# Second layer of a two-layer block: two chains of tokens in step, changed to two chains half a layer apart

### Which function is being tuned?

```
h = einsum("blv,dv->bld", x, Win) + bin
def body(h, p):                                  # four times
    y = silu(layernorm(h, l1w, l1b))
    y = sconv(y, phazor, last_conv)              # a decaying complex recurrence over the tokens
    h = h + y * scl                              # end of the phase half
    y = layernorm(h, l2w, l2b)
    y = silu(einsum("blf", y, w1) + b1)
    h = h + einsum("bld", y, w2) + b2            # end of the feed-forward half
h = layernorm(h, lnl_w, lnl_b)
x = x + einsum(h, Wout) + bout + einsum(x, W * mask)
```

### What does the change do?

In layer 1 the four sequences are again two chains of two sequences (x = 0 and x = 1), but chain 1 starts half a layer later. In each of seven steps one chain (m) is in its feed-forward half and the other (p) in its phase half; on every engine the instructions of m stand ahead of those of p, with two exceptions on VectorE (the phase products stand ahead of the hidden products) and one on ScalarE. Step 0 has chain 0 alone, the last step finishes chain 1 alone.

The residual stream is no longer kept in SBUF and centered by a matmul: it stays in PSUM (bank 7 or 0), kept centered because the weights that add to it are centered beforehand (`center_columns`, `csc`); `carry` puts the centered value back by a matmul with the identity. Each tile of the masked linear map gives one step's filler. Part of the setup of layer 1 (the normalized first four token tiles, their transposes, bias products) is put into the end of layer 0's last round. Two places in layer 0 also change: the loads of feed-forward tiles 16 and 17 are issued ahead of the store that waits for `dt_dve`, and in the first round of the scan stage (d = 0) the first gate's tanh stands ahead of the first decay on ScalarE, and its VectorE product right after the first silu.

Cut to its core (SP, POOL, ACT, DVE and PE parts in this order):

```diff
+            ffn_loads(16, 0)
+            ffn_loads(17, 1)
             sp.wait_ge(S["dt_dve"], DT_LINKS)
             cs_v = d_cs.rearrange("p (b t) -> p b t", b=BATCH)
             sp.dma_start(cs_d[:, :, 128:SPAN], cs_v).then_inc(S["cs_stored"], 16)
             sp.dma_start(cs_d[:, :, 0:128], d_c2).then_inc(S["cs_stored"], 16)
-            for n in range(8, FT):
+            for n in range(9, FT):
...
+            def power(x, n):
+                pool.wait_ge(C[x]["ve_done"], n + 1)
+                nc.gpsimd.tensor_tensor(lstat[:, 2 + x, :], lstat[:, x, :], minus_half.to_broadcast([128, 4]), ALU.pow).then_inc(C[x]["rs_ready"], 1)
+
             power_rows(4, 6, 2)
+            power(0, 0)
             power_rows(6, 8, 3)
-
-            def power(n):
-                for s in range(2):
-                    pool.wait_ge(S["ve_done"], 2 * n + s + 1)
-                    nc.gpsimd.tensor_tensor(lstat[:, 2 + s, :], lstat[:, s, :], minus_half.to_broadcast([128, 4]), ALU.pow).then_inc(S["rs_ready"], 1)
-
-            for l in range(DEPTH):
-                power(2 * l)
-                power(2 * l + 1)
-                if l == 0:
-                    pool.wait_ge(S["bt_ready"], 1)
-                for j in (2 * l, 2 * l + 1):
-                    pool.wait_ge(S["lin_added"], j + 1)
-                    nc.gpsimd.tensor_tensor(total[:, j, :], total[:, j, :], bias_o[:], ALU.add).then_inc(S["bias_added"], 1)
-            power(2 * DEPTH)
+            for t in range(1, 2 * DEPTH + 2):
+                first = t % 2
+                if t < 2 * DEPTH:
+                    power(1 - first, t - 1 + first)
+                    power(first, t - first)
+                elif t == 2 * DEPTH:
+                    power(0, t)
+                    power(1, t - 1)
+                if t <= 2 * DEPTH:
+                    if t == 1:
+                        pool.wait_ge(S["bt_ready"], 1)
+                    pool.wait_ge(S["lin_added"], t)
+                    nc.gpsimd.tensor_tensor(total[:, t - 1, :], total[:, t - 1, :], bias_o[:], ALU.add).then_inc(S["bias_added"], 1)
+            power(1, 2 * DEPTH)
...
                             biases()
+                            gate_tanh(d, 0)
+                        else:
+                            conv_tanh(d, 1)
                         decay(d, q, 0)
-                        if q == 1:
-                            gate_tanh(d, 0)
-                            conv_tanh(d, 1)
                         decay(d, q, 1)
...
+            def square_l1(x, n):
+                act.wait_ge(C[x]["hc_done"], n + 1)
+                h = PS[:, ACC[x], 0:SEQ]
+                if n % 2 == 0:
+                    nc.scalar.activation(hsq[:, x, :], h, ACT.Square, bias=cbias[:, n // 2:n // 2 + 1]).then_inc(C[x]["sqr_done"], 1)
+                    nc.scalar.activation(hcs[:, x, :], h, ACT.Identity, bias=cbias[:, n // 2:n // 2 + 1]).then_inc(C[x]["hcs_done"], 1)
+                else:
+                    nc.scalar.activation(hsq[:, x, :], h, ACT.Square).then_inc(C[x]["sqr_done"], 1)
+                    nc.scalar.activation(hcs[:, x, :], h, ACT.Copy).then_inc(C[x]["hcs_done"], 1)
+
+            def half_silu(x, l):
+                act.wait_ge(C[x]["n_done"], 2 * l + 1)
+                nc.scalar.activation(htz[:, x, :], hn[:, x, :], ACT.Tanh, scale=lhalf[:, l, 0:1], bias=lhalf[:, l, 1:2])
+                nc.scalar.activation(hv[:, x, :], hn[:, x, :], ACT.Identity, scale=lpar_all[:, l, 0:1], bias=lpar_all[:, l, 1:2]).then_inc(C[x]["v_done"], 1)
+
+            def hidden_act(x, l, *parts):
+
+                for f in parts:
+                    act.wait_ge(C[x]["up_done"], 2 * l + f + 1)
+                    up = PS[:, UP[f]:UP[f] + 2, 0:SEQ]
+                    nc.scalar.activation(halves(fft[:, x, f, :]), up, ACT.Tanh, scale=0.5, bias=b1p[:, 1, 2 * l + f:2 * l + f + 1])
+                    nc.scalar.activation(halves(ffv[:, x, f, :]), up, ACT.Identity, scale=0.5, bias=b1p[:, 1, 2 * l + f:2 * l + f + 1]).then_inc(C[x]["hv_done"], 1)
...
+            square_l1(0, 0)
...
+            half_silu(0, 0)
...
+            for t in range(1, 2 * DEPTH):
+                first = t % 2
+                square_l1(1 - first, t - 1 + first)
+                square_l1(first, t - first)
+                hidden_act(1 - first, (t - 1 + first) // 2, 0)
+                half_silu(first, (t - first) // 2)
+                hidden_act(1 - first, (t - 1 + first) // 2, 1)
+            square_l1(0, 2 * DEPTH)
+            square_l1(1, 2 * DEPTH - 1)
+            hidden_act(1, DEPTH - 1, 0, 1)
+            square_l1(1, 2 * DEPTH)
...
+                        if after_first:
+                            gate(d, 0)
...
+                    if q == 0 and not after_first:
+                        gate(d, 0)
...
+            def center_columns():
+                nc.vector.tensor_reduce(cmean[:], cen[:], mybir.AxisListType.X, ALU.add).then_inc(S["cen_step"], 1)
+                dve.wait_ge(S["cen_step"], 1)
+                nc.vector.tensor_scalar(cmean[:], cmean[:], 1.0 / DIM, None, ALU.mult).then_inc(S["cen_step"], 1)
+                dve.wait_ge(S["cen_step"], 2)
+                mean = cmean[:].rearrange("p (n a) -> p n a", a=1).to_broadcast([128, 2 * DEPTH + KT, DIM])
+                nc.vector.tensor_tensor(cen[:], cen[:], mean, ALU.subtract).then_inc(S["cen_step"], 1)
...
+            def var_eps(x, n):
+                dve.wait_ge(C[x]["var_done"], n + 1)
+                nc.vector.tensor_scalar(lstat[:, x, :], PS[:, VAR, 4 * x:4 * x + 4], EPS, None, ALU.add).then_inc(C[x]["ve_done"], 1)
+
+            def normed(x, n):
+                dve.wait_ge(C[x]["hcs_done"], n + 1)
+                dve.wait_ge(C[x]["spread_done"], n + 1)
+                nc.vector.tensor_tensor(hn[:, x, :], hcs[:, x, :], PS[:, ACC[x], SEQ:2 * SEQ], ALU.mult).then_inc(C[x]["n_done"], 1)
+
+            def phase_z(x, l):
+                dve.wait_ge(C[x]["v_done"], l + 1)
+                nc.vector.scalar_tensor_tensor(out=hv[:, x, :], in0=htz[:, x, :], scalar=1.0, in1=hv[:, x, :], op0=ALU.add, op1=ALU.mult).then_inc(C[x]["phase_step"], 1)
+                dve.wait_ge(C[x]["phase_step"], 5 * l + 1)
+                z = hv[:, x, :].rearrange("p (a t) -> p a t", a=1).to_broadcast([128, 2, SEQ])
+                nc.vector.tensor_tensor(hx[:, x], z, trig[:, :, l, :], ALU.mult).then_inc(C[x]["phase_step"], 1)
+
+            def phase_scans(x, l):
+                dve.wait_ge(C[x]["phase_step"], 5 * l + 2)
+                for r in range(2):
+                    nc.vector.tensor_tensor_scan(hu[:, x, r, :], geo[:, 8, l:l + 1].to_broadcast([128, SEQ]), hx[:, x, r, :], geo[:, 9 + r, l:l + 1], ALU.mult, ALU.add).then_inc(C[x]["phase_step"], 1)
+                dve.wait_ge(C[x]["phase_step"], 5 * l + 4)
+                nc.vector.tensor_tensor(hx[:, x], hu[:, x], trig[:, :, l, :], ALU.mult).then_inc(C[x]["phase_step"], 1)
+
+            def hidden(x, l, f):
+                dve.wait_ge(C[x]["hv_done"], 2 * l + f + 1)
+                nc.vector.scalar_tensor_tensor(out=ffh[:, x, f, :], in0=fft[:, x, f, :], scalar=1.0, in1=ffv[:, x, f, :], op0=ALU.add, op1=ALU.mult).then_inc(C[x]["hh_done"], 1)
+
+            def add_linear(j):
+                dve.wait_ge(S["lin_done"], j + 1)
+                nc.vector.tensor_tensor(total[:, j, :], total[:, j, :], PS[:, LIN, :], ALU.add).then_inc(S["lin_added"], 1)
...
+            phase_z(0, 0)
+            phase_scans(0, 0)
+            for t in range(1, 2 * DEPTH):
+                p, m = t % 2, 1 - t % 2
+                var_eps(m, t - m)
+                var_eps(p, t - p)
+                add_linear(t - 1)
+                normed(m, t - m)
+                normed(p, t - p)
+                phase_z(p, (t - p) // 2)
+                hidden(m, (t - m) // 2, 0)
+                hidden(m, (t - m) // 2, 1)
+                phase_scans(p, (t - p) // 2)
+            var_eps(0, 2 * DEPTH)
+            var_eps(1, 2 * DEPTH - 1)
+            add_linear(TT - 1)
+            normed(0, 2 * DEPTH)
+            normed(1, 2 * DEPTH - 1)
+            add_output(0, 2)
+            hidden(1, DEPTH - 1, 0)
+            hidden(1, DEPTH - 1, 1)
+            add_output(2, 4)
+            var_eps(1, 2 * DEPTH)
+            normed(1, 2 * DEPTH)
+            add_output(4, TT)
...
+            def linear(j, parts):
+
+                for kt in parts:
+                    a = mm(PS[:, LIN, :], xn2T[:, kt, j * 128:(j + 1) * 128], lin_w[:, kt, :], start=kt == 0, stop=kt == KT - 1, skip_group_check=True)
+                if parts[-1] == KT - 1:
+                    a.then_inc(S["lin_done"], 1)
...
+            def variance(x, n):
+                pe.wait_ge(C[x]["sqr_done"], n + 1)
+                at_least(pe, C[1 - x]["ve_done"], n + 2 * x - 1 + (1 - n % 2 if 0 < n + x < 2 * DEPTH else n % 2))
+                for blk in range(2):
```

(205 more changed lines are left out.)

238 lines of the change are left out of this document (56 added, 182 removed).

### What does the profiler show before the change?

One profiled execution on the slowest core, in us unless ns is written; L12 is line 12 of the kernel. 1 busy time (PEld: TensorE's weight loads), 2 busy tenths in 40 slices (PEclk: granted clock), 3 DMA queues, 4 the chain that ended last, 5 costly groups with the idle time before them and its releaser, 6 DMA issues.

```text
span 1865.0 us, 26595 instructions
## 1 busy us (share of the span) xinstructions
PE 1807.4 (97%) x9448; PEld 1406.5 (75%) x9448; DVE 1350.3 (72%) x1871; ACT 1164.1 (62%) x2410; POOL 767.0 (41%) x692
## 2 busy tenths in 40 slices
PE   6998997999999999999999999999999999999887
PEld 5787886787777777777877777777777777777544
DVE  6475446787778786978697768777877787778555
ACT  3352445677676766776686768676866676756333
POOL 4511232356335623562464346433733463323221
PEclk9999999999999999999999999999999999999988
DMA  4233442344234423442343234333532452333001
GB/s 139 72 120 96 142 143 82 119 127 151 71 132 138 147 69 130 130 142 79 114 157 114 86 125 154 100 108 118 159 96 91 142 160 73 113 109 117 5 1 46
DMA packets 172645, 206.01 MB, mean 110 GB/s; under 512 B 11617, under 2 KB 116449, under 8 KB 172386
## 3 DMA queue, kind: packets, MB, share of 16 engines
q1 hardware_dynamic: 172514, 204.32, 35.0%
HBM read 200.35 MB, written 3.93 MB: 110 GB/s over the span
## 4 chain that ended last, share of the span: by engine, by line
PE 91%; DVE 4%; ACT 1%; DMA 1%; issue 1%; POOL 0%; SPq 0%; POOLq 0%; DVEq 0%; ACTq 0%
PE PS L1350 24%; PE PS L1360 18%; PE PS L1406 18%; PE PS L1393 10%; PE PS L1321 8%; PE PS L1332 4%; PE PS L1371 3%; PE PS L1381 1%; DMA xb_raw<-up_wT_in 1%; PE PS L1526 1%; PE PS L1417 1%; PE PS L1561 1%; DVE hu L1246 1%; PE PS L1541 1%; DVE acc L1025 1%
## 5 line engine op out<-in xcount | busy, mean ns | idle before, releaser
L1025 DVE SCALAR_TENSOR_TENSOR acc<-PS,par_all,acc 128x510 f32<-128x510 f32 (+2 forms) x480 | 356.1, 742 | 197.6 <-ACT acc L658 193.2
L678 ACT ACTIVATE E<-csb,bias_t 128x256 f32<-128x256 f32 (+1 forms) x1024 | 381.3, 449 | 84.9 <-PE PS L1393 81.9
L345 POOL TENSOR_TENSOR wo_lo<-wo_raw,wo_hi 128x512 fp32r<-128x512 f32 x128 | 164.8, 1287 | 488.7 <-ACT wo_hi L702 488.7
L1040 DVE TENSOR_TENSOR E<-E,cbm 128x768 f32<-128x768 f32 x256 | 295.7, 1165 | 0.0
L1350 PE MATMUL PS<-xn_hi,wx_hi 128*128 128x512 f32 x640 | 265.5, 415 | 3.3 <-DVE acc L1025 3.3
L1350 PE MATMUL PS<-xn_lo,wx_hi 128*128 128x512 f32 x640 | 250.7, 392 | 0.0
L1350 PE MATMUL PS<-xn_hi,wx_lo 128*128 128x512 f32 x640 | 249.8, 390 | 0.0
L363 POOL TENSOR_TENSOR sqsum<-sqsum,sq 128x512 f32<-128x512 f32 x112 | 150.8, 1347 | 180.0 <-ACT sq L697 180.0
L1360 PE MATMUL PS<-xn_hi,wg_hi 128*128 128x512 f32 x512 | 211.1, 412 | 6.3 <-DVE sg L1044 6.3
L1406 PE MATMUL PS<-wo_hi,yn_hi 128*128 128x512 f32 x512 | 202.7, 396 | 1.8 <-DVE yn_lo L1059 1.2
L1360 PE MATMUL PS<-xn_hi,wg_lo 128*128 128x512 f32 x512 | 200.9, 392 | 0.0
(11 more groups left out here) (172 smaller groups left out, 3353.4 us busy)
## 6 DMA issues: line engine op xcount, KB each, us to landing
csb<-cs_rows SPq DMA_DIRECT2D x128, 768.0 KB, 5.1
wo_raw<-out_wT_in SPq DMA_DIRECT2D x128, 256.0 KB, 2.7
wx_raw<-in_wT_in SPq DMA_DIRECT2D x80, 256.0 KB, 2.9
wg_raw<-in_wT_in SPq DMA_DIRECT2D x64, 256.0 KB, 2.9
xb_raw<-gate_wT_in SPq DMA_DIRECT2D x28, 256.0 KB, 3.0
xb_raw<-up_wT_in SPq DMA_DIRECT2D x28, 256.0 KB, 3.3
dw_raw<-down_wT_in SPq DMA_DIRECT2D x28, 256.0 KB, 2.6
out<-total SPq DMA_DIRECT2D x8, 256.0 KB, 2.3
```

The lines of the kernel that those rows point to most:

```text
L345: nc.gpsimd.tensor_tensor(lo, value, hi.bitcast(F32), ALU.subtract).then_inc(done, 1)
L678: a = nc.scalar.activation(E[:, c % 2, b, h, ROWS[s]], csb[:, c % 2, h, b, ROWS[s]], ACT.Exp, bias=bias_t[:, 4 * (d % 2) + 2 * b + s, GH * ...
L1025: nc.vector.scalar_tensor_tensor(out=dst, in0=by_batch(PS[:, BX, :])[:, :, 0:SEQ - k], scalar=tap_par(d, t, 3 - k), in1=dst, op0=ALU.mult, ...
L1040: nc.vector.tensor_tensor(E[:, c % 2, b], E[:, c % 2, b], m, ALU.mult).then_inc(S["sc_done"], 1)
```

### What were the times without the change?

| what | before |
|---|---|
| median of three runs | 1864.62 us (1864.16 to 1864.63) |
| profiled execution, its own time | 1866.79 us |
| span in the trace | 1865.0 us |
| TensorE busy | 1807.4 us (97%) |
| VectorE busy | 1350.3 us (72%) |
| ScalarE busy | 1164.1 us (62%) |
| GpSimd busy | 767.0 us (41%) |
| 1780 to 1800 us: TensorE, VectorE, ScalarE, GpSimd busy | 15.70, 11.72, 7.11, 4.44 us |
| 1780 to 1800 us: granted clock of TensorE, share of full speed | 0.74 |

### What did the forecast say?

In layer 1 no engine was taken as full; a dependent chain sets the end. From 1864.6 us it took 8 us for layer 0 waits and 5 us for layer 1: about 1851 us, range 1839 to 1861 us.

### Did it help?

The edit hardly moved the run time (+0.42%).

The changed kernel takes 1871.51 us (median of 7 runs, 1869.22 to 1875.34) against 1864.62 us before: 0.4% slower, clear of the noise, ratio 1.0042 with a 95% interval of 1.0033 to 1.0052. The profiled execution took 1869.22 us, its span is 1867.0 us.

A forecast was written before the change was run, and what follows sets the result against it.

The forecast's parts named there:

- the two waits there: Layer 0, TensorE: waits for the feed-forward sum (most of 4.9 us) and first gate (3 of 6.3 us) shrink; about 8 us.
- The wait for the gate: Layer 0: TensorE's wait for the first gate, whose tanh stood behind two decays; 3 of its 6.3 us were to go.
- The start: Layer 1: the seven steps begin about 8 us earlier because chain 0 begins while layer 0's last sums are added.
- The step: Layer 1: half a layer of both chains, its longest path through both chains summed to 12.6 us.
- the two powers on GpSimd: Layer 1: part of the step's longest path, 1.0 us each, two per half layer.
- four linear products a step: Layer 1: 0.94 us each, fit beside the path, nearly fill TensorE and should lift its clock.
- The comparison: Layer 1: a 12.6 us step against 13.4 us for an old half layer, half of a 26.9 us layer.
- nine half-layer steps for eight: Layer 1: the new form needs nine half-layer steps where the old one needs eight; counted against the gain.
- a gain of 5 us on layer 1: Layer 1: net gain from the earlier start, seven 12.6 us steps and a shorter end, despite the added step.
- the end of the layer: Layer 1: one last feed-forward half and fewer output tiles after the seven steps; no size given.
- The rival: Layer 1: second chain queues on every engine, linear products delay the down product; 14.8 us steps, 1867 us; slower chance 0.06.

### Why was the prediction wrong?

**The main cause.** Between the end of the first phase half and the end of the last, the staggered layer makes seven half-layer steps, the old one six half layers, and a step is no shorter than an old half layer: 14.8 against 13.2 us with the clock as granted, and 13.3 against 12.2 us when idle matmuls, whose results nobody reads, hold TensorE at full clock in both. Putting two chains half a layer apart pays, the earlier start aside, only if the step gets shorter by more than a seventh, and it got longer.

Two things made it long. One is the order: with the feed-forward chain first, the phase chain's path goes through the other chain's statistics, linear product and up product, and its scans wait for the other's hidden products. With the phase chain first on every engine the kernel took 1860.87 instead of 1871.51 us, at the same mean granted clock of 0.82 in these steps. The other is the clock: with idle matmuls in TensorE's pauses and the old order it took 1858.73 us. With both, a step took 11.5 us and the kernel 1847.88 us, and the extra step still wasn't paid for: the old layer behind the same layer 0, with idle matmuls, took 1844.42 us. An estimate says why: in the changed kernel's two steps at full clock the matmuls keep TensorE busy for 10.43 and 10.51 us, so seven steps of this work can't take less than about 73 us, which is what the six old half layers took with the clock held (73.2 us).

**Layer 0: right, a little low.** I forecast 8 us for the two waits there. The layer 0 edits alone took the old kernel from 1863.6 to 1852.2 us, 9.5 us by the ratio of runs and 11 us by the medians. The wait for the gate went whole, 6.3 us, where I had counted 3.

**The start: near.** I had the staggered layer begin about 8 us earlier. With the clock held in both it begins 7 us earlier than the old layer behind the same layer 0; with the clock as granted, 3.5 us in the traces.

**The step: this is what failed.** I summed a step's path to 12.6 us. The sum was half a microsecond short: the two steps with full clock last 13.1 and 13.2 us. The path was nearly the right one; where I had the two powers on GpSimd, the trace has the second variance, a linear product and its addition on VectorE. But I took for granted that four linear products a step would nearly fill TensorE and lift its clock. Even at full clock TensorE was busy for only 10.5 of 13.2 us, and in five of seven steps the granted clock was 0.69 to 0.88 and the mean step 14.8 us. Holding the clock with idle matmuls brought 12.8 us.

**The comparison: also wrong.** I held the 12.6 us against 13.4 us for an old half layer. Those 13.4 us contained slow clock; at full clock it is 12.2 us. A step computed at full clock was set against a half layer that was measured at mixed clock, so even the step I forecast was no gain.

**The count.** I knew of nine half-layer steps for eight, yet set a gain of 5 us on layer 1. By my own figures the seven steps were 88.2 us against 80.4 us for six half layers, which uses up the 8 us of earlier start; all 5 us had to come from the end of the layer, for which I gave no price. In the traces, with the old layer behind the same layer 0 to hold it against, the start gave 3.5 us and the end 3.7 us, and the steps cost 26.0 us where my figures say 7.8. Layer 1 lost 17 to 19 us; of the 24 us between the forecast and that trace the steps make 18, the later start most of the rest.

**The rival.** The way to slower that I named, a step of 14.8 us that ends at 1867 us, has the very step that was measured; 1871.5 us came. I gave slower a chance of 0.06. The reason I gave for it, the second chain queued behind the first on every engine, is borne out by the run with the phase chain first, but that queue was in my 12.6 us already, and the rival had no clock in it: the queue alone made 13.1 to 13.3 us, and the rest of the 14.8 was the clock. That the figure agrees so well is luck.

### What carries over to other kernels?

Staggering two dependent chains adds one stage for its filling, so the stage has to shrink by more than its share; write down which chain's path is the longer and put that one first in every engine's program, or it will walk through the other's work. Compare stage lengths at the same granted clock only: durations from a stretch at mixed clock and durations summed from full-clock instructions are not the same unit. A stretch with many short pauses of TensorE is worth trying with idle matmuls in them before its schedule is rebuilt: here they gave 8 us by the medians on the old layer (1852.17 to 1844.42 us; 10 us by the ratios) and 13 us on the new one (1871.51 to 1858.73 us).

### What did the hardware show?

The clock fell in steps where TensorE never paused for long. In the changed kernel's steps the longest wait of TensorE was 1.26 us, and yet the granted clock went to 0.50, that is to 1.2 GHz, for stretches of 3 to 10 us. One such fall, microsecond by microsecond, in windows of 1 us of the kernel after (columns: window, its length, busy time and instruction count of TensorE, its weight loads, VectorE, ScalarE and GpSimd, granted clock of TensorE, share of the DMA engines, GB/s):

```profile
1794.00:1795.00 1.00, 0.19 (x2) 0.00 (x0) 0.96 (x3) 0.00 (x0) 0.00 (x0) 1.00 0.00 0
1795.00:1796.00 1.00, 0.55 (x3) 0.50 (x4) 0.39 (x1) 0.00 (x0) 0.00 (x0) 1.00 0.00 0
1796.00:1797.00 1.00, 0.58 (x3) 0.17 (x1) 0.00 (x0) 0.39 (x2) 0.00 (x0) 1.00 0.00 0
1797.00:1798.00 1.00, 0.95 (x4) 0.92 (x4) 0.00 (x0) 1.00 (x3) 0.00 (x0) 0.55 0.00 0
```

TensorE was busy for 0.19, 0.55 and 0.58 us of the three microseconds ahead of the fall, waiting for the scans and the product behind them, then for the squares. The slow stretch lasted until 1807.3 us, through microseconds in which TensorE was busy all the time. Its cost is seen in one and the same instruction group: the up product took 1.13 us at full clock and 2.08 us at the lower level, the linear piece of two matmuls 0.98 and 1.92 us. The Trainium skill, "TensorE: Matmul & The Clock Gate", section "A second HAM failure mode: psum-queue depth-cycling", tells of a bf16 kernel, cycling through PSUM banks, in which short, frequent idle times between groups of matmuls made the clock swing between its two levels. This trace agrees, with pauses of 1.26 us at the most; and with the pauses filled by matmuls that do nothing, the clock stayed at 1.00 in all seven steps. A pause doesn't always bring a fall: after one of 0.85 us ahead of the phase matmuls (at 1812.2 us) the clock stayed up for the whole step, after one of 0.45 us (at 1780.7 us) it fell 2.7 us later, and after each of the three of 1.25 and 1.26 us it fell within 5 us. What decides between them was not shown.

The changed kernel's seven runs spread over 6.1 us (1869.22 to 1875.34), the kernel before over 2.6 us in the runs beside them. Whether the steps with a fall differ from run to run is not shown, as one trace was kept; the old layer 1 behind the changed layer 0 spread over 6.6 us in four runs (1850.05 to 1856.65), so the spread need not come from these steps.
